# Attention heads on 32 partitions in plain fp32, in a layer of causal attention and routed experts

## The edit

Queries and keys of a head go to 32 partitions of their own (16 features, one row for the negated maximum, the rest zeros), straight from transposes in PSUM, in plain fp32; four heads fill the 128 partitions, and the score matmuls read 32 rows each. The parts in DRAM and their loads go. Value projections and the choice of experts move into the stream of maxima, and the routing tables and scatters come earlier. The mask of the diagonal tiles stays a bf16 matmul over 128 rows. Maxima go head by head within a tile and, in the expert stage, two at every second expert. Weights of four groups of experts are loaded ahead in place of two. The sums of eight results become three additions by halves, and the projection of the last four tiles is split in two halves of the features, the first ahead of the last block.

```diff
@@ attention_order
-        units = [("max", g, i, j, u) for i in range(c * CT, (c + 1) * CT) for j in range(HG)
-                 for u in range(len(a_units(i)))]
+        units = [("max", g, i, j, u) for i in range(c * CT, (c + 1) * CT) for u in range(len(a_units(i)))
+                 for j in range(HG)]
...
+    first = stream.index(("neg",) + BLOCKS[0]) + 1
+    for t in range(NT):
+        stream.insert(first + t, ("choose", t))
+    for t in range(NT):
+        stream.insert(3 * t + 2, ("v", t))
...
-                    if j == 1 and s >= first + LAG:
+                    if j == HG - 1 and s >= first + LAG:
                         order.append(("pv", s - LAG))
...
+    order += [("post", m), ("att_second",)] + [("last", t) for t in range(CT, NT)]
@@ expert_order
-            order += late_stream[:1]
-            late_stream = late_stream[1:]
+            if n % 2 == 0:
+                order += late_stream[:2]
+                late_stream = late_stream[2:]
@@ build: constants, tiles
-CHOOSE_STEP, RANK_STEP, WEIGHT_STEP, SCATTER_STEP = 1, 9, 10, 11
-SORT_STEP = 12
-SCATTER_UNITS = 84
-TILE_STEPS = (16, 18, 20, 21, 22, 24)
+RANK_STEP, WEIGHT_STEP, SCATTER_STEP, SORT_STEP = 0, 1, 2, 4
+SCATTER_UNITS = 100
+TILE_STEPS = (8, 10, 12, 13, 14, 16)
-AHEAD = 24
+AHEAD = 26
...
-        qz = [sb("qz0", [P, 2, HG, HALF], F32R)]
-        kz = [sb("kz0", [P, 2, HG, HALF], F32R)]
...
+        qT = sb("qT", [P, G, N])
+        kT = sb("kT", [P, G, N])
...
-        neg_hi = sb("neg_hi", [HG * CT, 2, 2, P], F32R)
-        neg_lo = sb("neg_lo", [HG * CT, 2, 2, P], F32R)
+        neg = sb("neg", [HG * CT, 2, 2, P])
...
+        def head(tile, g, j, first, width):
+
+            return tile[j * SLOT_ROWS:(j + 1) * SLOT_ROWS, g, first:first + width]
@@ SyncE
-            def store_parts(c):
...
-            def stage_k(g, c):
...
-            def stage_q(g, c):
...
             def place_negmax(g, c):
                 sp.wait_ge(s_neg, BLOCKS.index((g, c)) + 1)
...
+                sp.dma_start(qT[DK::SLOT_ROWS, g, c * HALF:(c + 1) * HALF],
+                             neg[:, g % 2, c, :]).then_inc(s_negd[BLOCKS.index((g, c))], 16)
...
-            for q in range(2):
+            for q in range(RING):
...
                 load_weights(q, quad_values(q))
@@ TensorE
-                for b in range(4):
-                    last = pe.transpose(ps[:, 6 + t % 2, b * P:(b + 1) * P], qk_rot[:, t % 2, b * P:(b + 1) * P],
-                                        ident[:, :])
+                for g in range(2 * G):
+                    last = pe.transpose(ps[:, 4 + 2 * (g // G) + t % 2, g % G * P:(g % G + 1) * P],
+                                        qk_rot[:, t % 2, g * HG:(g + 1) * HG, :].rearrange("p h c -> p (h c)"), ident[:, :])
...
-                pe.matmul(bank[:, 0:width], head_rows(qz, g, j, i, P), kz[g % SLOTS][0:P, lo // HALF, j, 0:width],
+                pe.matmul(bank[:, 0:width], head(qT, g, j, i * P, P), head(kT, g, j, lo, width),
                           start=True, stop=True).then_inc(s_ap, 1)
...
-                last = pe.matmul(bank[:, lo:hi], head_rows(kz, g, j, kt, P), qz[g % SLOTS][0:P, c, j, lo:hi],
+                last = pe.matmul(bank[:, lo:hi], head(kT, g, j, kt * P, P), head(qT, g, j, c * HALF + lo, hi - lo),
                                  start=True, stop=True, skip_group_check=True)
                 if on_diagonal(s):
                     last = pe.matmul(bank[:, lo:lo + P], ident_b[:, :], mask_kq[:, :], start=False, stop=True,
...
+            def project_first(t):
...
+                pe.matmul(last_out(t), attT[:, 0, t * P:(t + 1) * P], w_out_sb[:, 0, :], start=True, stop=False,
+                          skip_group_check=True)
...
+            def project_second(t):
+                pe.wait_ge(s_ad, a_no[("att_second",)] + 1)
+                pe.matmul(last_out(t), attT[:, 1, t * P:(t + 1) * P], w_out_sb[:, 1, :], start=False, stop=True,
+                          skip_group_check=True).then_inc(s_last, 1)
@@ VectorE, ScalarE
+            def k_out(t):
+                dve.wait_ge(s_qkT, t + 1)
+                dve.tensor_copy(kT[:, :, t * P:(t + 1) * P],
+                                ps[:, 6 + t % 2, :].rearrange("p (g n) -> p g n", n=P)).then_inc(s_kT, 1)
...
+            def q_out(t):
+                act.wait_ge(s_qkT, t + 1)
+                act.activation(qT[:, :, t * P:(t + 1) * P], ps[:, 4 + t % 2, :].rearrange("p (g n) -> p g n", n=P),
+                               ACT.Copy).then_inc(s_qT, 1)
...
-                wait_turn(dve, s_sum, t)
-                dve.tensor_reduce(y_sum(t), y_in[t].rearrange("p k d -> p d k"), AX.X, ALU.add).then_inc(s_sum, 1)
+                for half in (K // 2, K // 4):
+                    link(dve.tensor_tensor(y_in[t][:, 0:half, :], y_in[t][:, 0:half, :], y_in[t][:, half:2 * half, :], ALU.add))
+                dve.tensor_tensor(y_in[t][:, 0, :], y_in[t][:, 0, :], y_in[t][:, 1, :], ALU.add).then_inc(s_sum, 1)
```

More of the change, by code:

```diff
@@ L75 @@
 P_SLOTS = 4
-CHOOSE_STEP, RANK_STEP, WEIGHT_STEP, SCATTER_STEP = 1, 9, 10, 11
-SORT_STEP = 12
-SCATTER_UNITS = 84
-TILE_STEPS = (16, 18, 20, 21, 22, 24)
+RANK_STEP, WEIGHT_STEP, SCATTER_STEP, SORT_STEP = 0, 1, 2, 4
+SCATTER_UNITS = 100
+TILE_STEPS = (8, 10, 12, 13, 14, 16)
 EARLY_BLOCKS = 6
-SUM_STEPS = (38, 39, 41, 43, 45, 46, 47)
+SUM_STEPS = (40, 42, 43, 45, 46, 47, 48, 49)
 NEGMAX_QUADS = (10,)
 LATE_POST_STEP, POST_STEP, OUT_STEP = 38, 43, 45
[L84 to L87, removed]
+SLOT_ROWS = VW
 def spares_until(q):
@@ L146, in ahead @@
         nonlocal taken
-        while stream and (taken < count or stream[0][0] == "neg"):
+        while stream and (taken < count or stream[0][0] != "max"):
             order.append(stream.pop(0))
@@ L152, in others @@
         here = []
-        if CHOOSE_STEP <= s < CHOOSE_STEP + NT:
-            here.append(("choose", s - CHOOSE_STEP))
         if s == RANK_STEP:
@@ L171, in others @@
             here += [("out", t) for t in range(2 * (s - OUT_STEP - 1), 2 * (s - OUT_STEP - 1) + 2)]
+        if s == OUT_STEP + 2:
+            here.append(("att_first",))
+        if s == OUT_STEP + 4:
+            here += [("pre", t) for t in range(CT, NT)]
         return here
@@ L256, in build @@
         WIN = 3 * D + E
-        qk_parts = dram("qk_parts", [2 * D, 2, N])
         slots = dram("slots", [PAIRS + CAP, ROW])
@@ L281, in build @@
         v_aug = sb("v_aug", [P, NT, H, VW])
-        qz = [sb("qz0", [P, 2, HG, HALF], F32R)]
-        kz = [sb("kz0", [P, 2, HG, HALF], F32R)]
[L285 to L289, removed]
+        qT = sb("qT", [P, G, N])
+        kT = sb("kT", [P, G, N])
+        ring = [sb("tile_bufs", [P, max(RING // 2 * Q_ROW, EG * K * D)])]
         mx = sb("mx", [P, 2, 2, HG, CT])
         mx_low = sb("mx_low", [P, 2, HG, CT])
-        neg_hi = sb("neg_hi", [HG * CT, 2, 2, P], F32R)
-        neg_lo = sb("neg_lo", [HG * CT, 2, 2, P], F32R)
+        neg = sb("neg", [HG * CT, 2, 2, P])
         probs = sb("probs", [P, P_SLOTS, HG, HALF])
@@ L385, in build @@
         rope_s = front_sb("rope_s", [P, 2, 2 * D])
-        qk_rot = front_sb("qk_rot", [P, 2, 2 * D])
+        qk_rot = front_sb("qk_rot", [P, 2, 2 * H, SLOT_ROWS])
         front.close()
[L388 to L392, removed]
+        ring.append(sb("tile_bufs_b", [P, max(RING // 2 * Q_ROW, EG * K * D)]))
         quads = [ring[b // 2][:, b % 2 * Q_ROW:(b % 2 + 1) * Q_ROW] for b in range(RING)]
@@ L420, in build @@
         s_zero = sem("zeros_ready")
-        s_blank = [sem(f"spare_rows_zeroed{b}") for b in range(SLOTS)]
-        s_clear = [sem(f"ones_and_zeros_placed{b}") for b in range(SLOTS)]
         s_zeroed = sem("spare_slots_zeroed")
@@ L435, in build @@
         s_qkT = sem("qk_transposed")
[L436 to L439, removed]
+        s_pad = sem("head_rows_padded")
+        s_qT = sem("queries_ready")
+        s_kT = sem("keys_ready")
         s_ap = sem("a_unit_made")
@@ L443, in build @@
         s_neg = sem("negmax_ready")
-        s_negd = [[sem(f"negmax_placed{b}{c}") for c in range(2)] for b in range(SLOTS)]
+        s_negd = [sem(f"negmax_placed{m}") for m in range(len(BLOCKS))]
         s_bp = sem("scores_made")
@@ L478, in build @@
         s_turn = sem("tile_may_be_written")
+        s_last = sem("last_tiles_projected")
+        s_added = sem("last_tiles_added")
         s_out = sem("stored")
@@ L483, in build @@
         order = attention_order()
-        a_order = [unit for unit in order if unit[0] in ("max", "neg", "total", "ranks", "sorted", "table", "post", "att", "out")]
+        a_order = [unit for unit in order if unit[0] in ("max", "neg", "total", "ranks", "sorted", "table", "post", "att", "out",
+                                                         "att_first", "att_second")]
         a_no = {unit: n for n, unit in enumerate(a_order)}
@@ L488, in build @@
         late_units = early_units + sum(unit in a_no for unit in order[first_expert:last_expert])
```

(147 more changed lines are left out.)

25 lines of the change are left out of this document (removed).

## What the kernel has to compute

```python
xn = _layernorm(x, axis=-1)
x = x + attn(xn, wq, wk, wv, wo) + moe(xn, gate_weight, w_gate, w_up, w_down)
# attn
q = _apply_rope(einsum('bsd,hkd->bhsk', x, wq), sin, cos)
k = _apply_rope(einsum('bsd,hkd->bhsk', x, wk), sin, cos)
scores = einsum('bhqk,bhsk->bhqs', q, k) / sqrt(dk)
attn = softmax(where(causal, -inf, scores), axis=-1)
out = einsum('bhqs,bhsv->bqhv', attn, v)
return einsum('bsf,df->bsd', out, wo)
# moe, per token
topk_w, topk_idx = top_k(softmax(x @ gate_weight.T), 8)
y = sum(topk_w / sum(topk_w) * (silu(x @ w_gate[e]) * (x @ w_up[e])) @ w_down[e])
```

## Baseline

| | before |
|---|---|
| time, median of 3 runs | 406.55 us (402.46 to 410.12) |
| time of the profiled execution | 406.55 us |
| its span in the profile | 404.7 us |
| TensorE matmul busy | 330.7 us (82%), 2010 instructions |
| VectorE busy | 243.7 us (60%) |
| ScalarE busy | 173.1 us (43%) |
| GpSimd busy | 174.9 us (43%) |
| mean granted TensorE clock | 0.924 of full speed |
| DMA | 74.71 MB in 46384 packets |

### Its profile

One profiled execution on the slowest core, in us unless ns is written; L12 is line 12 of the kernel. 1 busy time (PEld: TensorE's weight loads), 2 busy tenths in 40 slices (PEclk: granted clock), 3 DMA queues, 4 the chain that ended last, 5 costly groups with the idle time before them and its releaser, 6 DMA issues.

```text
span 404.7 us, 7174 instructions
## 1 busy us (share of the span) xinstructions
PE 330.7 (82%) x2010; PEld 222.8 (55%) x2010; DVE 243.7 (60%) x810; ACT 173.1 (43%) x444; POOL 174.9 (43%) x191
## 2 busy tenths in 40 slices
PE   1598946998769959979629999999999789898574
PEld 1245623555335435434219888887888779643253
DVE  7876463998876979720003556655657623249984
ACT  2033303554126516558413545544545436677110
POOL 2758830000066747777500554555554435601110
PEclk9999975999898968999957999999999988999898
DMA  7007966370022328649346799999989822289111
GB/s 226 1 0 259 233 221 130 86 152 2 0 97 102 130 100 219 236 145 344 122 130 178 242 328 318 343 352 329 286 278 306 286 91 74 104 332 426 73 52 52
DMA packets 46384, 74.71 MB, mean 185 GB/s; under 512 B 7368, under 2 KB 34536, under 8 KB 45320
## 3 DMA queue, kind: packets, MB, share of 16 engines
q1 hardware_dynamic: 34104, 49.33, 39.7%
q0 software_dynamic: 6576, 20.06, 13.4%
q10 hardware_dynamic: 5664, 4.85, 3.9%
HBM read 48.41 MB, written 25.54 MB: 183 GB/s over the span
## 4 chain that ended last, share of the span: by engine, by line
PE 47%; DVE 21%; DMA 8%; POOL 8%; issue 8%; SPq 3%; ACT 3%; ACTq 3%; DVEq 0%; POOLq 0%
PE ps L1176 13%; PE ps L1068 7%; PE ps L1184 5%; PE ps L1130 5%; PE ps L1114 5%; DVE ps L1477 4%; PE ps L1168 3%; DMA qz<-neg_lo 3%; DVE tile_bufs L1633 3%; DVE mx_low L1480 3%; ACTq L958 2%; DMA qk_parts<-probs 2%; POOL y_all L811 2%; PE ps L1161 2%; POOL qk_rot L776 2%
## 5 line engine op out<-in xcount | busy, mean ns | idle before, releaser
L886 ACT ACTIVATE probs<-ps 128x512 f32<-128x512 f32 (+3 forms) x192 | 86.3, 494 | 102.1 <-PE ps L1117 86.0
L791 POOL DMA_INDIRECT slots<-rows,slot_i x64 | 61.6, 962 | 83.5 <-ACT probs L886 73.5
L811 POOL DMA_INDIRECT y_all<-rows,dst x64 | 61.4, 959 | 80.4 <-ACT rows L917 67.0
L1068 PE MATMUL ps<-kz,qz 128*128 128x512 f32 (+3 forms) x192 | 82.7, 445 | 12.0 <-DVE mx L1477 6.6
L1114 PE MATMUL ps<-qz,kz 128*128 128x512 f32 (+3 forms) x192 | 71.9, 404 | 10.5 <-DMA qz<-neg_lo 8.5
L1477 DVE CUSTOM_DVE_ANT_0 ps<-ps,mask_qk 128x128 f32<-128x128 f32 (+3 forms) x128 | 61.7, 500 | 20.5 <-PE ps L1068 18.9
L1068 PEld LDWEIGHTS ps<-kz,qz 128*128 128x128 f32 x192 | 39.2, 207 | 37.3 <-DVE mx L1477 20.9
L1574 DVE SCALAR_TENSOR_TENSOR probs<-probs,ps 96x128 f32<-96x128 f32 (+2 forms) x64 | 19.3, 301 | 62.8 <-ACT probs L912 62.4
L1114 PEld LDWEIGHTS ps<-qz,kz 128*128 128x128 f32 x192 | 38.9, 206 | 31.1 <-ACT probs L886 16.5
L1480 DVE TENSOR_REDUCE mx_low<-ps 128x1 f32<-128x512 f32 x64 | 43.9, 685 | 4.9 <-PE ps L1068 4.3
L1176 PE MATMUL ps<-probs,tile_bufs 128*96 128x128 f32 (+2 forms) x256 | 41.6, 309 | 3.2 <-DVE probs L1578 2.6
(11 more groups left out here) (183 smaller groups left out, 423.5 us busy)
## 6 DMA issues: line engine op xcount, KB each, us to landing
tile_bufs<-w_gu SPq DMA_DIRECT2D x32, 192.0 KB
tile_bufs_b<-w_gu SPq DMA_DIRECT2D x32, 192.0 KB
tile_bufs<-slots SPq DMA_DIRECT2D x32, 140.0 KB
tile_bufs_b<-slots SPq DMA_DIRECT2D x32, 140.0 KB
qk_parts<-probs SPq DMA_DIRECT2D x4, 1024.0 KB, 6.2
qz<-qk_parts SPq DMA_DIRECT2D x16, 256.0 KB, 5.6
tile_bufs<-y_all SPq DMA_DIRECT2D x4, 1024.0 KB, 7.9
tile_bufs_b<-y_all SPq DMA_DIRECT2D x4, 1024.0 KB, 16.2
```

The source lines that it names most:

```text
L791: pool.indirect_dma_start(slots[:, :], bass.IndirectOffsetOnAxis(ap=slot_i[:, t, k:k + 1], axis=0), rows[:, t, :], None).then_inc(s_scat, 16)
L811: pool.indirect_dma_start(y_all[:, :], bass.IndirectOffsetOnAxis(ap=dest, axis=0), y_sb[:, u, :], None).then_inc(s_wr[u], 16)
L886: act.activation(probs[:, s % P_SLOTS, j, lo:hi], ps[:, B_BANKS[n % len(B_BANKS)], lo:hi], ACT.Exp, scale=DK ** -0.5).then_inc(s_be, 1)
L1068: pe.matmul(bank[:, 0:width], head_rows(qz, g, j, i, P), kz[g % SLOTS][0:P, lo // HALF, j, 0:width], start=True, stop=True).then_inc(s_ap, 1)
```

## Timing with the edit

Slower: a run takes 48.8% more time than it did.

The changed kernel took 607.74 us (median of 12 runs, 597.61 to 623.59) against 406.07 us before in the same series (12 runs): a ratio of 1.488, 95% interval 1.478 to 1.497. The profiled execution took 613.23 us; its span is 611.4 us, its mean granted TensorE clock 0.709, where the kernel before had 0.924.

The account below looks back on a forecast made before the run. Bound first by a wait for heads through DRAM, then by TensorE's queue. From 406.5 us, experts 10 us earlier and sums 10 us shorter gave 386 us, the split's 3 us offsetting serial scores' 3; range 358 to 410.

Parts of the forecast that it names:

- the length of the early attention stage: Attention ahead of the experts: 130.7 us grows to 157 us, mostly by 24 us for 96 masked scores, ending near 200 us.
- serial fp32 scores: Tail: scores of the last head group, run serially in plain fp32, cost 3 us.
- Masks as a fence: Masked attention: each mask uses all 128 rows and separates overlapping pairs; 96 masked scores cost 0.25 us more each, 24 us.
- strongest way to the slower side: Masked attention: masks prevent any score overlap, 96 scores cost about 0.4 us more each again, time 424 us; slower given 0.17.
- The front: Before attention: without DRAM staging, scores start near 43 us instead of 64.4 us, 21 us gained.
- The gap ahead of the experts: Between attention and experts: routing first removes the 14.6 us gap, so experts begin about 10 us earlier.
- The sums of eight results: Tail: each of eight sums falls from 3.84 to about 2.5 us, 10 us less on VectorE.
- the split of the last projection: Tail: splitting the last projection saves 3 us.

## Review

### Why the prediction was wrong

The forecast was 386 us, faster by 5%; the time was 607.74 us, slower by 49%.

**The main cause** is that with score matmuls on 32 rows of the array TensorE was granted the lower of its two clock levels (0.50, 1.2 GHz) for most of the attention, and that in plain fp32 they are long enough for TensorE to set the time of the whole attention. With only the rows changed back to 128 (which adds up the scores of four heads, so that kernel tells of the time alone), the mean granted clock went from 0.709 to 0.983 and the time from 607.7 to 516.7 us, though no two score matmuls overlapped any more. With float32r (one pass in place of plain fp32) as well the time fell to 389.5 us, 0.953 of the kernel before. Read along that path, of the 202 us lost the 32 rows cost 91 and plain fp32 cost 127, and the rest of the change gave back 17 (406.1 - 389.5); along the other path, over float32r on 32 rows (447.3 us), plain fp32 costs 160 and the 32 rows 58, so the two make each other worse.

**The step that failed** is the length of the early attention stage. The forecast took 130.7 us before to 157 us after, ending near 200 us, from products priced at the upper level of the clock (1.07 us for one of 512 columns, 2.07 at the lower level); it had no term for the clock. The experts, which wait for that stage, started at 360.3 us. In between, 77 to 360 us, the granted clock was 0.58 (0.90 in the corresponding stage before). A maximum, a score and a mask took 1.22 us where the clock was 1.00 (both of 512 columns) and 2.23 us where it was 0.50 (384 and 512 columns). As an estimate, the 283 us of that stage times 0.58 are 164 us at the upper level, close to the 157 us of the forecast, so for this stage the clock is what was missing; no run held this kernel at the upper level throughout. The tail, where the last head group's scores ran at a clock of 0.61, took 98.9 us from the last expert result on, in place of 52.6. There a size failed as well: the forecast put 3 us for serial fp32 scores, and with 128 rows, at a clock near the upper level, the tail took 62.8 us in plain fp32 and 45.1 in float32r, 17.7 us apart.

The Trainium skill says, in "TensorE: Matmul & The Clock Gate", Part 1, that the array is throttled by default and that activity releases the throttle. The trace has the two levels, and adds a caution: TensorE was busy 277 of 283 us in the early attention stage and yet at 0.58, while it was busy 149 of 155 us in the expert stage at 0.97. The clock cannot be read from the engine's busy time.

**Masks as a fence.** The forecast said that each mask over 128 rows lies between one pair of scores and the next. That was right. Its strongest way to the slower side, 424 us, was that masks keep any two score matmuls from overlapping. That did not come: a maximum and a score start 10 ns apart (115.35 and 115.36 us) and run side by side. With the masks on 32 rows, so that they start beside other matmuls, the kernel took 521.3 us in place of 607.7, and from the first score for the exponential on 454.4 us in place of 534.1: the fence was worth some 80 us, at a clock that those masks did not lift (0.61 in the stage). Masks made wider, over up to 512 columns of 128 rows, left the time at 607.3 us.

**The front.** The forecast read the first score matmul of the kernel before at 64.4 us and expected one at 43 us, 21 us gained. The row was misread: at 64.4 us the second kind, the scores for the exponential, began; the maxima began at 46.3. After the change the maxima began at 37.0 us and the scores for the exponential only at 77.3, since value projections and maxima in front of them ran at a clock of 0.54. With the masks made wider, and with them on 32 rows, that stretch holds the same work; in those executions it had a clock of 0.82 and 0.81, and the scores began at 65 us. With 128 rows and float32r they began at 59.7 us, so the new front as a whole, with the value projections moved into it, gained 4.7 us there, not 21.

**The gap ahead of the experts** was to go, and it did: the last product with the values and the first transposes of the experts follow each other at 360.3 us. It gave nothing, as that moment had moved by 150.6 us. In the kernel with 128 rows and float32r the experts began 9.2 us earlier than before, there after an idle wait of 4.5 us for rows of tokens whose loads queue behind those of weights.

**The sums of eight results** were to take 2.5 us each in place of 3.84. VectorE's timeline of the changed kernel shows the two halvings and the last addition of one sum:

```profile
597.55 1.94 DVE L1578 TENSOR_TENSOR tile_bufs_b<-tile_bufs_b 128x1024 f32<-128x1024 f32 x2
599.52 0.43 DVE L1579 TENSOR_TENSOR tile_bufs_b<-tile_bufs_b 128x256 f32<-128x256 f32 x1
```

That is 1.94 + 0.43 = 2.37 us, near the 2.5 of the forecast. Six of the eight sums were hidden under the slow scores; this one and the last, 597.6 to 602.7 us, stand in the chain of waits behind the last scores. With 128 rows and float32r the tail was 7.5 us shorter than before. What the split of the last projection, priced at 3 us, is worth alone no run shows.

### What to carry to other kernels

Before packing small matmuls into rows of the array, price them at both levels of the clock: here two side by side at the lower level (2.23 us with their mask) lost to the same two in a row at the upper (1.61 us). Look at the granted clock of each stage beside the busy time, and keep matmuls that need all rows out from between packed ones, as each of them ends the overlap. When two kinds of matmul have nearly the same operands, read which of them a row of the chain is before a gap is put down to what it waits for.

### What the runs showed of the hardware

The low clock came with 32 rows in either number type: 0.58 and 0.56 in the early attention stage with plain fp32 and float32r, against 0.99 and 0.90 with 128 rows. What exactly the clock follows stays open: the runs show which of these kernels had which level, and in the changed kernel the clock rose to 1.00 near 215 us, among unmasked scores where maxima and scores of several heads stood side by side, stayed there through the first masked ones, and was 0.50 again from 236 us; from 260 to 284 us it was 1.00 once more. So 32 rows do not fix the level. Nor, as far as one execution of each kernel shows, do the instructions alone: in the first maxima and value projections the changed kernel's profile shows 0.50 from 38 to 66 us, and the same work in the kernel with wider masks, in another execution, came back to 1.00 by 44 us.

Overlap of row tiles itself is real. In the chain of waits of the changed kernel, among unmasked scores without maxima, at a clock of 0.50 (start, duration, line, records; two records make one product):

```profile
301.93 2.10 PE ps L1026 x6
304.68 2.07 PE ps L1026 x2
```

Three products of three heads took 2.10 us, one took 2.07. "TensorE: Matmul & The Clock Gate" of the Trainium skill, Part 3, gives a measured speedup of 3.07 for four row tiles of 512 columns; three here gave 3 x 2.07 / 2.10 = 2.96 within the group. The fourth head waited for a bank that ScalarE had not emptied.
